# Six passes of a four-layer graph network: TensorE's programs as register loops, and VectorE's node sums interleaved with other instructions

**Profile.** One profiled execution on the slowest core, in us unless ns is written; L12 is line 12 of the kernel. 1 busy time (PEld: TensorE's weight loads), 2 busy tenths in 40 slices (PEclk: granted clock), 3 DMA queues, 4 the chain that ended last, 5 costly groups with the idle time before them and its releaser, 6 DMA issues.

```text
span 4353.3 us, 53110 instructions
## 1 busy us (share of the span) xinstructions
PE 2480.5 (57%) x12670; PEld 2044.2 (47%) x12670; DVE 2121.3 (49%) x5069; ACT 2098.3 (48%) x4649; POOL 2741.1 (63%) x2818
## 2 busy tenths in 40 slices
PE   6777784445443444534444755657444437777774
PEld 4666643444432444423333555555433335555553
DVE  5888844556563555640000222221000049999998
ACT  2888853344332334344333534333443327777773
POOL 4777704777717777537777377771777746666661
PEclk9999996555565555555555877778555559999996
DMA  5555503333313333211111233330111123333331
GB/s 181 155 161 160 159 13 73 78 84 85 80 37 82 81 78 81 55 43 53 53 53 52 79 106 106 106 106 29 53 53 53 53 62 99 97 97 97 97 97 30
DMA packets 303591, 360.55 MB, mean 83 GB/s; under 512 B 71579, under 2 KB 244560, under 8 KB 303024
## 3 DMA queue, kind: packets, MB, share of 16 engines
q0 software_dynamic: 102496, 236.78, 20.6%
q1 hardware_dynamic: 198198, 116.08, 10.0%
q10 hardware_dynamic: 2684, 5.18, 0.4%
HBM read 340.45 MB, written 17.32 MB: 82 GB/s over the span
## 4 chain that ended last, share of the span: by engine, by line
POOL 37%; DVE 21%; issue 21%; PE 13%; DVEq 3%; DMA 3%; ACT 1%; ACTq 0%; SPq 0%
POOL big L532 25%; POOL big L545 12%; DVE big L1292 6%; PE ps L664 4%; DVE h_sb L1320 2%; DVE w_run L1595 2%; PE ps L588 1%; DVE ps L1312 1%; PE ps L602 1%; PE ps L775 1%; DMA big<-table_gat,src_idx 1%; DVE big L1615 1%; DMA big<-table_sage,src_block 1%; PE ps L869 1%; DVEq L1292 1%
## 5 line engine op out<-in xcount | busy, mean ns | idle before, releaser
L532 POOL DMA_INDIRECT big<-table_sage,src_block x1173 | 1107.5, 944 | 592.1 <-issue 352.8
L545 POOL DMA_INDIRECT big<-table_gat,src_idx x832 | 785.8, 944 | 491.1 <-issue 244.7
L1292 DVE TENSOR_TENSOR big<-big,ps 128x257 f32 (+3 forms) x1664 | 586.8, 353 | 174.3 <-issue 21.6
L518 POOL DMA_INDIRECT rows<-table_pool,src_idx x416 | 476.4, 1145 | 266.4 <-PE ps L801 119.9
L532 POOL DMA_INDIRECT big<-table_mlp,src_block x391 | 370.6, 948 | 169.2 <-issue 116.7
L1060 ACT ACTIVATE rows<-iota,dst_rel 128x128 f32<-128x128 f32 x768 | 243.6, 387 | 260.6 <-PE ps L869 174.8
L869 PE MATMUL ps<-big,rows 128*128 x864 | 197.2, 401 | 256.4 <-DMA big<-table_sage,src_block 252.0
L1292 DVE TENSOR_TENSOR y_sb<-y_sb,ps 128x128 f32 x416 | 119.5, 287 | 418.4 <-PE ps L874 373.6
L869 PEld LDWEIGHTS ps<-big,rows 128*128 128x128 f32 x864 | 170.6, 294 | 282.7 <-issue 282.4
L664 PE MATMUL ps<-w_sb,ea_sb 128*128 128x256 f32 x832 | 209.0, 395 | 123.6 <-DVE h_sb L1320 112.1
L1075 ACT ACTIVATE chain<-chain 4x4 f32<-4x4 f32 (+1 forms) x24 | 7.1, 295 | 533.1 <-DVE y_sb L1506 533.1
(11 more groups left out here) (300 smaller groups left out, 6507.8 us busy)
## 6 DMA issues: line engine op xcount, KB each, us to landing
ea_sb<-in_ea_blocks SPq DMA_DIRECT2D x832, 64.0 KB
ea_sb<-rel_rows SPq DMA_DIRECT2D x208, 128.0 KB
big<-table_sage,src_block POOLq DMA_INDIRECT x1173, 2.5
big<-table_gat,src_idx POOLq DMA_INDIRECT x832
big<-neg_rows SPq DMA_DIRECT2D x104, 128.0 KB, 3.2
rows<-table_pool,src_idx POOLq DMA_INDIRECT x416
big<-table_mlp,src_block POOLq DMA_INDIRECT x391, 2.8
w_sb<-in_wpack ACTq DMA_DIRECT2D x1, 2374.0 KB, 13.1
```

The source lines that it names most:

```text
L518: pool.indirect_dma_start(to[g % 2][:, j, 0:ROW[k]], None, table[k], bass.IndirectOffsetOnAxis(src_idx[:, step:step + 1], 0)).then_inc(loa ...
L532: pool.indirect_dma_start(ring[:, (block + RING_FIRST[k]) % (n * G), :], None, table[k], bass.IndirectOffsetOnAxis(src_block[:, block:bloc ...
L545: pool.indirect_dma_start(ring[:, step % GAT_RING, :], None, table[k], bass.IndirectOffsetOnAxis(src_idx[:, step:step + 1], 0))\
L1292: dve.tensor_tensor(to, to, bank_of(j), ALU.add).then_inc(accumulated, 1)
```

**Starting point.**

- time, median of 3 runs: 4356.11 us (4355.38 to 4359.52)
- profiled execution: time, span: 4355.13 us, 4353.3 us
- busy share of the span: PE, DVE, ACT, POOL: 57%, 49%, 48%, 63%
- chain that ended last: POOL, DVE, issue, PE: 37%, 21%, 21%, 13%
- granted TensorE clock, mean: 0.72

**Reference program.**

```python
h = elu(concat([x[src], edge_attr]) @ W1a + b1a) @ W1b + b1b          # "mlp"
x = layernorm(x + elu(concat([x, segment_mean(h, dst)]) @ W2a + b2a) @ W2b + b2b)
x = layernorm(x + gat_conv(elu(gat_conv(x, 4 heads)), 1 head))        # "gat1", "gat2"
for Ws, Wn, b in three_layers:                                        # "sage0", "sage1", "sage2"
    h = relu(h @ Ws + (segment_sum(h[src], dst) * inv_deg) @ Wn + b)  # starts from h = x
x = layernorm(x + h)
m = x[src] + edge_attr                                                # "pool"
a = segment_softmax(m, dst)
x = layernorm(x + relu(segment_sum(m * a, dst) @ mlp_w.T + mlp_b) * scale + x)
```

**Patch.** TensorE's six passes become loops over registers: group numbers, semaphore targets and addresses that depend on the group are computed at run time. To make the loop bodies equal, the sage rings shrink from 13 to 12 groups, gat's one-hot buffers from 10 to 8, and gat's transposed weights use one PSUM bank instead of two in turn.
On VectorE, the four additions to the accumulator alternate with independent instructions: in mlp with the four additions of node rows of the group two later, in gat1 and gat2 with the weighing and the marking of other groups. The division of the mlp pass's sums by the counts is cut into seven pieces, each with its own signal.

```diff
-RING_GROUPS = {"mlp": 12, "sage0": 13, "sage1": 13, "sage2": 13}
+RING_GROUPS = {"mlp": 12, "sage0": 12, "sage1": 12, "sage2": 12}
...
+            def mlp_slot(g, b):
+                if has(g):
+                    edge_products(g, b)
+                if has(g, 2):
+                    sum_hidden(g - 2, b)
+
             pe.wait_ge(read_by["dve"], fills_read(FIRST_FILL["mT"], "dve"))
-            for g in range(NG + 2):
-                if g < NG:
-                    edge_products(g)
-                if g >= 2:
-                    sum_hidden(g - 2)
-
-            pe.wait_ge(mean_ready, 1)
+            slots(pe, mlp_slot, 2)
+
...
+                for x in range(2):
+                    slots_of_batch(x)
+                with pe.Fori(2, NK) as x:
+                    slots_of_batch(x)
+                for x in range(NK, NK + 2):
+                    slots_of_batch(x)
...
+                with pe.Fori(apart, loops) as i:
+                    for u in range(SAGE_LOOP):
+                        sum_group(i, u)
+                        if k == "sage0" and u % 6 == 5:
+                            column_self_term(i, u // 6)
...
-            def add_node_terms(g):
-                slots_of = step_ints(mybir.EngineType.DVE, slot_i["mlp"], g, RING_GROUPS["mlp"] * G - 1)
-                blocks = min(g, NBG - 1)
-                dve.wait_ge(edge_product, g + 1)
-                dve.wait_ge(ring_filled[blocks % RING_GROUPS["mlp"]], RING_COUNT["mlp", blocks])
+            def node_terms_and_sums(g):
+                if g < NG:
+                    slots_of = step_ints(mybir.EngineType.DVE, slot_i["mlp"], g, RING_GROUPS["mlp"] * G - 1)
+                    blocks = min(g, NBG - 1)
+                    dve.wait_ge(edge_product, g + 1)
+                    dve.wait_ge(ring_filled[blocks % RING_GROUPS["mlp"]], RING_COUNT["mlp", blocks])
+                if g >= 2:
+                    tiles = step_ints(mybir.EngineType.DVE, tile_i, g - 2, NT - 1)
+                    if g == 2:
+                        dve.wait_ge(acc_zeroed, 1)
+                    dve.wait_ge(summed, g - 1)
+                    add = adding("mlp", g - 2, tiles, lambda j: ps[:, 4 + j, 0:SUMS["mlp"]].unsqueeze(1),
+                                 lambda t: mean[:, bass.ds(t, 1), :])
                 for j in range(G):
-                    ins = dve.tensor_tensor(pre(g % 2)[:, j:j + 1, :], pre(g % 2)[:, j:j + 1, :],
-                                            ring_of("mlp")[:, bass.ds(slots_of[j], 1), :], ALU.add)
-                ins.then_inc(pre_ready, 1)
+                    if g < NG:
+                        ins = dve.tensor_tensor(pre(g % 2)[:, j:j + 1, :], pre(g % 2)[:, j:j + 1, :],
+                                                ring_of("mlp")[:, bass.ds(slots_of[j], 1), :], ALU.add)
+                        if j == G - 1:
+                            ins.then_inc(pre_ready, 1)
+                    if g >= 2:
+                        add(j)
...
             for g in range(NG + 2):
-                if g < NG:
-                    add_node_terms(g)
+                node_terms_and_sums(g)
                 if 1 <= g <= NG:
                     join_hidden(g - 1)
-                if g >= 2:
-                    add_sums(g - 2)
...
-            link(dve.tensor_tensor(mean, mean, inv_row[:, :].unsqueeze(2).to_broadcast([P, NT, SUMS["mlp"]]),
-                                   ALU.mult))
-            dve.sem_inc(mean_ready, 1)
+            for tiles in packs(4):
+                of = slice(tiles[0], tiles[-1] + 1)
+                dve.tensor_tensor(mean[:, of, :], mean[:, of, :],
+                                  inv_row[:, of].unsqueeze(2).to_broadcast([P, len(tiles), SUMS["mlp"]]), ALU.mult)\
+                   .then_inc(mean_ready, 1)
...
                     if q >= ADD:
-                        add_sums(q - ADD)
+                        add = adding_sums(q - ADD)
+                    add(0)
                     if WEIGH <= q < NG + WEIGH:
-                        weigh(q - WEIGH)
+                        weigh(q - WEIGH, add)
+                    else:
+                        add(1)
+                    add(2)
                     if q + 1 < NG:
                         mark_nodes(q + 1)
+                    add(3)
```

More of the change, by code:

```diff
@@ L27 @@
 PAD_NODE = NODES - 1
-RING_GROUPS = {"mlp": 12, "sage0": 13, "sage1": 13, "sage2": 13}
+RING_GROUPS = {"mlp": 12, "sage0": 12, "sage1": 12, "sage2": 12}
+SAGE_LOOP = 12
 RING_FIRST = {"mlp": 9, "sage0": 0, "sage1": 0, "sage2": 0}
@@ L178, in program @@
         gat_onehots = [buf for tile in (onehot, rows) for b in range(2) for buf in groups_in(tile[:, b])]
-        gat_onehots += [buf for tile in (w_run, s_run) for b in range(2) for buf in groups_in(tile[:, b, :])]
+        gat_onehots += [buf for b in range(2) for buf in groups_in(w_run[:, b, :])]
+        assert BATCH % len(gat_onehots) == 0 and SAGE_LOOP % len(sage_onehots) == 0
         def onehots_of(k):
@@ L656, in _, with edge_products, sum_hidden @@
               .then_inc(fill_done, 1)
-            def edge_products(g):
-                if g >= 2:
+            def edge_products(g, b):
+                if not early(g, 2):
                     pe.wait_ge(elu_ready, g - 1)
-                pe.wait_ge(ea_loaded[g % 2], 16 * G * (g // 2 + 1))
+                pe.wait_ge(ea_loaded[b], 16 * G * (half(g, b) + 1))
                 for j in range(G):
-                    mm = pe.matmul(pre(g % 2)[:, j, :], ea_sb[:, g % 2, j, :], weight("W1a", 1), start=True, stop=True)
+                    mm = pe.matmul(pre(b)[:, j, :], ea_sb[:, b, j, :], weight("W1a", 1), start=True, stop=True)
                 mm.then_inc(edge_product, 1)
-            def sum_hidden(g):
+            def sum_hidden(g, b):
                 pe.wait_ge(elu_ready, g + 1)
@@ L670, in sum_hidden @@
                 for j in range(G):
-                    if g:
-                        pe.wait_ge(accumulated, G * (g - 1) + j + 1)
-                    mm = pe.matmul(ps[:, 4 + j, 0:SUMS["mlp"]], onehot[:, g % 2, j, :], elus[:, g % 2, j, :],
+                    if not early(g, 1) and j % 2 == 0:
+                        pe.wait_ge(accumulated, G * (g - 1) + j + 2)
+                    mm = pe.matmul(ps[:, 4 + j, 0:SUMS["mlp"]], onehot[:, b, j, :], elus[:, b, j, :],
                                    start=True, stop=True)
                 mm.then_inc(summed, 1)
-            pe.wait_ge(read_by["dve"], fills_read(FIRST_FILL["mT"], "dve"))
-            for g in range(NG + 2):
-                if g < NG:
-                    edge_products(g)
-                if g >= 2:
-                    sum_hidden(g - 2)
-            pe.wait_ge(mean_ready, 1)
+            def mlp_slot(g, b):
[3 more added lines that the diff above has]
+                    sum_hidden(g - 2, b)
+            pe.wait_ge(read_by["dve"], fills_read(FIRST_FILL["mT"], "dve"))
+            slots(pe, mlp_slot, 2)
             mean = sum_rows("mlp")
@@ L688, in _ @@
                     bank = fill("mT", 7 * m + u)
+                    pe.wait_ge(mean_ready, u + 1)
                     for i, t in enumerate(tiles):
@@ L715, in attention_pass, with add_terms @@
                 pe.wait_ge(adst_ready, n + 1)
[L717 to L722, removed]
+                def add_terms(x, s):
+                    tiles = step_values(mybir.EngineType.PE, tile_i, x * BATCH + s, NT - 1)
+                    pe.wait_ge(rel_ready, at + x * BATCH + s + 1)
+                    if s == 0 and not early(x, 1):
                         pe.wait_ge(terms_joined, batch_at + x)
@@ L725, in add_terms @@
                         at_j = (s * G + j) * 3 * heads
-                        mm = pe.matmul(ps[:, 0, at_j:at_j + 3 * heads], rel_T[:, g % 2, j * P:(j + 1) * P],
+                        mm = pe.matmul(ps[:, 0, at_j:at_j + 3 * heads], rel_T[:, s % 2, j * P:(j + 1) * P],
                                        adst[:, bass.ds(tiles[j], 1), 0:3 * heads].rearrange("p o h -> p (o h)"),
@@ L732, in turn_logits @@
                     pe.wait_ge(logits_ready, batch_at + x + 1)
-                    if x:
+                    if not early(x, 1):
                         pe.wait_ge(below_max_ready, batch_at + x)
-                    pe.transpose(ps[0:R, 1, 0:P], logits[:, 0:R], ident[:, :]).then_inc(logits_turned, 1)
+                    pe.transpose(ps[:, 1, 0:P], logits, ident[:, :]).then_inc(logits_turned, 1)
                 def turn_ends(x):
@@ L741, in turn_ends @@
                         mm = pe.matmul(ps[0:heads, 1, P + i * STEPS:P + (i + 1) * STEPS],
-                                       row_ends[0:R, i * heads:(i + 1) * heads], step_of_row[0:R, :],
+                                       row_ends[:, i * heads:(i + 1) * heads], step_of_row,
                                        start=True, stop=True)
@@ L749, in turn_carries @@
                     for i in range(2):
-                        mm = pe.matmul(ps[0:R, 1, 2 * P + i:2 * P + i + 1],
```

(123 more changed lines are left out.)

**Forecast.** It took GpSimd's gathers to bound the gather passes and VectorE and TensorE in line to bound the deciding mlp pass: 4356 + 348 + 43 (clock) - 6 (division) = 4741 us, range 4680 to 4890.

**Effect.** New time over old: 1.126, so slower.

| | before | after |
|---|---|---|
| time, median | 4356.32 us | 4904.99 us |
| ratio, 95% interval | | 1.126 [1.125, 1.127] |
| span of the profiled execution | 4353.3 us | 4902.3 us |
| granted TensorE clock, mean | 0.72 | 0.68 |

A forecast was written before the change was run, and what follows sets the result against it.

The forecast's parts named there:

- the cut division: Behind the mlp pass: cutting the division gives back about 6 of 7.13 us.
- the waits fall in line: Mlp pass: merged additions wait for edge products and one-hot sums, both behind VectorE's join; 8.1 us a group.
- the sum over the pass: Mlp pass: 104 groups at 3.35 us more each add 348 us.
- The step that failed: Mlp pass: idler TensorE may lose clock, as in sage1 (granted 0.75); 43 us counted.
- a third: Mlp pass: share taken of the 130 us that a 0.75 clock would add, 43 us.
- The sign: Mlp pass: TensorE's lost clock would add time, 43 us counted.
- the other passes do not move: Five passes from gat1 to sage2: TensorE's loops fit into waits at GpSimd's gather pace, so times hardly move.

**Why the prediction had the cause right and the size wrong.**

The prediction was 4741 us, 4680 to 4890; measured were 4905 us, 549 us more than before instead of 385.

**The main cause.** In the mlp pass VectorE's additions of the node rows to TensorE's edge products of group g, and its additions of TensorE's one-hot sums of group g-2, were merged into one run, which waits for both inputs before its first instruction. Both inputs, the edge products of g and the one-hot sums of g-2, start only when VectorE has joined group g-2 (the edge products wait for its buffer, the one-hot sums for its result), and that join is now its last instruction before the run. So the two engines, which used to overlap, take turns. With the old order on VectorE put back into the changed kernel, TensorE's loops and all else kept, it took 4356.15 us, ratio to the kernel before 0.9997 [0.9988, 1.0007]. The merged order alone, in the kernel before, took 4915 us. No run put the sums ahead of the join without alternating them with the node rows. An estimate from the same rows is 7.4 us a group for it, against 7.9 with both at that clock (the four sums take 2.12 us behind the one-hot sums, the eight alternating additions 2.65), so that most of the loss would come of the place ahead of the join; this is not shown by a run.

The loss in its two parts, from the runs:

| part | us | from |
|---|---|---|
| the engines in line, at TensorE's old clock | 311.6 | 4667.77 (changed kernel, TensorE kept at work by added products, one run) - 4356.15 (order put back) |
| TensorE's lower clock, which comes of its waiting | 237.2 | 4904.99 (changed kernel) - 4667.77 |
| loops, rings, gat's order and the cut division together | -0.2 | 4356.15 - 4356.32 (kernel before) |

The parts are good to a few us: the runs with the order put back alone spread from 4354.0 to 4362.0 us.

**Right: the waits fall in line.** The forecast was a group of 8.1 us instead of 4.77 at unchanged clock. With the clock held at 0.99 by added products on TensorE it was 7.96 and 7.82 us in turn.

**Too large by a tenth: the sum over the pass, 348 us against 311.6.** It charged 3.35 us to each of 104 groups. With the clock held the group averaged 7.90 us, 0.2 less than forecast: the eight additions took 2.65 us together and not 2.9. And the 4.77 us were not the average of the groups before, which was 4.81 (4.86 with TensorE's loop and the old order), since some groups took up to 5.20. So a group lost 3.04 to 3.09 us, or 316 to 321 us in all; the 5 to 10 us from there to 311.6 are not explained and lie near the spread of the runs.

**The step that failed: the clock, 43 us against 237.** The prediction took the granted clock of another pass, 0.75 in sage1, let it stretch TensorE's 3.8 us of work by 1.3 us a group (130 us), and then counted a third of that. Both choices were wrong: even the whole 130 us is little more than half of what was measured. A mean clock of a stretch covers work and idle time alike. In the changed pass the mean was 0.67, but the edge products, which come right after over 4 us without work, ran at 0.50 throughout, and the clock rose only during the one-hot sums: 3.78 us instead of 1.99, and 2.4 to 2.5 instead of 1.90, so 2.3 us a group. 104 x 2.3 = 239 us is the measured part. With products added into TensorE's waits the clock stayed at 0.99 and the kernel took 237.2 us less. The sign was known, and there was no ground for a third.
The Trainium skill, page "TensorE: Matmul & The Clock Gate", section "HAM oscillation — how this bites in real kernels", describes a like case: in a loop whose bursts of products are parted by waits for DMA, each burst starts throttled. This trace agrees, with 0.50 in the edge products of a group; the waits here are for VectorE.

**Right: the other passes do not move.** From the first attention pass to the end every place of the chain is late by the same 549 to 550 us. In these passes a gather is issued every 1.25 us on GpSimd, before and after, and TensorE's loops fit into the waits that this leaves. No run had the loops there without VectorE's new order; shown is that all changes there together cost nothing.

**Nearly right: the cut division.** With the old order on VectorE it gives back 4.8 us (forecast 6), from the start of the division to the first products of the next stage; in the changed kernel, where TensorE's products behind it ran in part at the lower clock, it gives 3.0 (16.8 us against 19.8 before). The mlp pass in TensorE's loop form takes the 4.8 us again: with the old order on VectorE, most second groups came 0.13 to 0.15 us later than in the written-out program, and the division started 5.6 us later.

**What to carry to other kernels.**

Before two runs of instructions on one engine are merged, write down for each what it waits for and which instruction of the same engine releases that: here the additions of the sums had run beside TensorE's edge products only because they stood behind the join that releases both, and an order with fewer waits between instructions on VectorE (29 us less busy time) cost 312 us in waits between engines.
When a change makes TensorE wait some 4 us in each turn of a loop, as here, do not price its next burst at the mean clock of some stretch, but between two bounds: full clock, and half clock throughout. On 3.7 us of work a group that is 0 to 3.7 us more; here it was 2.3, as the edge products ran at half clock throughout and the one-hot sums in part. A few idle-time products that write where nobody reads tell in one run how much of a loss is the clock.

**What the runs showed of the hardware that was not expected.**

Adding work to TensorE made the kernel 237 us faster: about 2.85 us of products in the idle stretch of each group held the clock at 0.99, where it had been 0.67.
In the changed kernel the clock swings in nearly every group: 0.50 in the edge products (3.77 or 3.78 us in 98 of the 102 groups behind the first two), rising in the one-hot sums, falling in the 4.06 us of idle time behind them. With 1.04 us of idle time in a group, as in the kernel before, it stayed at 1.00. At the end of the mlp pass, where a group has one-hot sums and no edge products, these too ran wholly at the lower level, 3.79 us instead of 1.90:

```profile
1126.20 3.79 PE L675 MATMUL ps<-h_sb,onehot 128*128 128x257 f32 x8 [4.09 <-DVE h_sb L1358]
```

A loop over registers on TensorE shows in a tight ring of waits: with the old order on VectorE groups came after 4.76 and 4.9 us in turn, with "issue" as the releaser in the later ones, where the written-out program gave 4.77 in most. What in the loop takes that time is not shown. With the merged order it cost nothing: groups came after 10.15 and 10.32 us in turn with the loop, and after 10.24 without it, 10.23 on average in both. In the gather-bound passes it cost nothing that can be seen.
